# Mamba layer: where the pieces of the ternary weights are loaded and summed

### What does this kernel compute?

```python
x = x + mamba(layernorm(x))      # A: rms norm, projection, conv, scan, gate, output projection
x = x + ternary_ffn(layernorm(x))  # B
x = x + linear_attention(layernorm(x))  # C
x = x + int8_ffn(layernorm(x))   # D

def mamba(x):
    xn = x * rsqrt(mean(x*x) + eps) * norm_scale
    gate, ssm_in, dt_raw, B, C = split(xn @ w_in)
    h = silu(conv_bias + sum(conv_weight[k] * xp[:, k:k+T] for k in range(4)))
    dt = softplus(dt_raw + dt_bias)
    # recurrence over time, 32 heads of 64, 64 states: s = exp(A dt) s + B dt h ; y = C s
    return x + (y * silu(gate)) @ w_out

def ternary(w):                  # B's weights W1, W2
    scale = max(mean(abs(w)), 1e-8)
    return clip(round(w / scale), -1, 1)
```

### Which lines change?

The pieces get two buffers of their own instead of three shared ones. To make room, `cvt` uses the memory of `eb`, and `rms` and `var` that of `t1`. In each of the four tiles ten pieces are loaded and summed in the scan (one sum after steps 3, 6, ... 30) and six beside the output projection: after the tile's last gate and the norm scales of the next tile. The waits that kept the scan and the pieces apart go.

```diff
@@ -85,13 +85,12 @@
     xn = P.sb("xn", [128, KC * TILE], BF16)
     mean = P.sb("mean", [128, TILE], F32)
-    var = P.sb("var", [128, TILE], F32)
     rstd = P.sb("rstd", [128, TILE], F32)
-    rms = P.sb("rms", [128, TILE], F32)
     ptmp = [P.sb(f"ptmp{i}", [128, TILE], F32) for i in range(2)]
     sbm = [P.sb(f"sbm{i}", [128, TILE + 4], BF16) for i in range(4)]
     halo = P.sb("halo", [128, 64], BF16)
-    cvt = [P.sb(f"cvt{i}", [128, TILE], F32) for i in range(2)]
+
+    ws = [P.sb(f"ws{i}", [128, 1024], F32) for i in range(2)]
     hb = P.sb("hb", [128, 16 * TILE], BF16)
     sg = [P.sb(f"sg{i}", [128, TILE], BF16) for i in range(NG)]
     Xd = [P.sb(f"Xd{i}", [128, 16 * 192], BF16) for i in range(2)]
@@ -121,15 +120,11 @@
     sdtb = P.sb("sdtb", [NH, 1], F32)
     negA = P.sb("negA", [NH, 1], F32)
     epsr = P.sb("epsr", [128, 1], F32)
-
-
-    U = Scope(nc, main, "pAw_")
-    X2 = U.sb("X2", [128, DI], BF16)
-    eb = [U.sb(f"eb{i}", [128, TILE], F32) for i in range(2)]
-    CE = [U.sb(f"CE{i}", [128, TILE], BF16) for i in range(4)]
-    U.close()
-    V = Scope(nc, main, "pAy_")
-    ws = [V.sb(f"ws{i}", [128, 1024], F32) for i in range(3)]
+    X2 = P.sb("X2", [128, DI], BF16)
+    CE = [P.sb(f"CE{i}", [128, TILE], BF16) for i in range(4)]
+
+    eb = [P.sb(f"eb{i}", [128, TILE], F32) for i in range(2)]
+    cvt = eb
     U = Scope(nc, main, "pAu_")
     Ef = [U.sb(f"Ef{i}", [128, TILE], F32) for i in range(4)]
@@ -138,6 +133,7 @@
     U = Scope(nc, main, "pAv_")
     xq = [U.sb(f"xq{i}", [128, TILE], BF16) for i in range(4)]
     t1 = [U.sb(f"t1_{i}", [128, TILE], F32) for i in range(2)]
+    rms, var = t1
     U.close()
     eps = G["eps"]
@@ -158,18 +154,18 @@
     S = P.sems("d_ini d_late d_x0 d_x0b d_x1 d_x2 d_x3 d_c0 d_c1 d_c2 d_c3 d_c4 d_c5 d_w0 d_w1 d_w2 d_w3 d_w4 d_w5 d_w6 d_w7 "
                "d_L v_sel v_ini a_eA v_eA a_xq p_st a_ln v_ln v_xn g_res "
                "p_pj a_pj a_cx v_cv a_cv a_dt v_dt p_ms v_ms a_bt p_gt a_gt p_hT v_X v_X2 p_sU v_st a_sb g_dec "
-               "d_s0 d_s1 d_s2 a_ws p_E a_E v_M p_y a_y g_CE v_yg p_w p_o v_o")
+               "d_s0 d_s1 a_ws p_E a_E v_M p_y a_y g_CE v_yg p_w p_o v_o")
     G["ring"] = [S["d_w%d" % k] for k in range(NS)], 16 * NU * ntiles // NS
-    def load_piece(e, i, k):
-
-        if k % 16 == 0 or k == 48:
-            e.wait_ge(S["p_y"], 32 * (i + 1))
-            e.wait_ge(S["p_sU"], 4 * (i + 1))
-        if k >= 3:
-            e.wait_ge(S["a_ws"], k - 2)
-        e.dma_start(ws[k % 3][:], G["B_piece"](k)).then_inc(S["d_s%d" % (k % 3)], 16)
+    def load_piece(e, k):
+
+        if k >= 2:
+            e.wait_ge(S["a_ws"], k - 1)
+        e.dma_start(ws[k % 2][:], G["B_piece"](k)).then_inc(S["d_s%d" % (k % 2)], 16)
+
+
+    AFTER_SCAN = {38: 10, 40: 11, 44: 12, 46: 13, 48: 14, 49: 15}
     def x_tile(i, c):
         return xr[:, c * T + i * TILE:c * T + (i + 1) * TILE]
@@ -225,11 +221,13 @@
                 if u == 24 and i + 1 < ntiles:
                     e.dma_start(xv[:, :, (i + 1) * TILE:(i + 2) * TILE],
                                 xi[:, :, (i + 1) * TILE:(i + 2) * TILE]).then_inc(S["d_x%d" % (i + 1)], 16)
-                if i > 0 and u in range(2, 18, 2):
-                    load_piece(e, i - 1, 16 * (i - 1) + 8 + (u - 2) // 2)
-                if u >= 42:
-                    for k in ([16 * i + u - 42] if i + 1 < ntiles else [48 + 2 * (u - 42), 49 + 2 * (u - 42)]):
-                        load_piece(e, i, k)
+                if u in (29, 30):
+                    load_piece(e, 16 * i + u - 29)
+                if u == 32:
+                    for k in range(2, 10):
+                        load_piece(e, 16 * i + k)
+                if u in AFTER_SCAN:
+                    load_piece(e, 16 * i + AFTER_SCAN[u])
                 if n >= NS:
                     e.wait_ge(*unit_used(n - NS))
                 e.dma_start(ring[n % NS][:], wt[u]).then_inc(S["d_w%d" % (n % NS)], 16)
@@ -261,8 +259,8 @@
         e.activation(var[:], var[:], AF.Exp, scale=-0.5).then_inc(S["a_ln"], 1)
     def sum_piece(e, k):
-        e.wait_ge(S["d_s%d" % (k % 3)], 16 * (k // 3 + 1))
-        e.activation(ws[k % 3][:], ws[k % 3][:], AF.Abs,
+        e.wait_ge(S["d_s%d" % (k % 2)], 16 * (k // 2 + 1))
+        e.activation(ws[k % 2][:], ws[k % 2][:], AF.Abs,
                      accum_out=G["acc"][:, k:k + 1]).then_inc(S["a_ws"], 1)
     def conv_silu(e, i, c):
@@ -283,8 +281,6 @@
     def exp_L(e, i, p):
         n = 16 * i + p
-        if p == 0 and i > 0:
-            e.wait_ge(S["a_ws"], 16 * i)
         e.wait_ge(S["p_E"], 48 * i + nth_eL(p) + 1)
         if n >= 2:
             e.wait_ge(S["g_CE"], n - 1)
@@ -367,8 +363,6 @@
                     e.activation(R3[:], R3[:], AF.Exp).then_inc(S["a_dt"], 1)
                 if c >= 1:
                     conv_silu(e, i, c - 1)
-                if i > 0 and c % 2 == 1:
-                    sum_piece(e, 16 * (i - 1) + 8 + c // 2)
             conv_silu(e, i, 15)
             e.wait_ge(S["p_ms"], 2 * i + 1)
             if i > 0:
@@ -389,6 +383,8 @@
                     y_out(e, i, (m - 3) // 2)
                 if m % 8 == 3 and 4 * i + m // 8 < 4 * ntiles - 1:
                     state_cast(e, i, m // 8)
+                if m % 3 == 0 and m > 0:
+                    sum_piece(e, 16 * i + m // 3 - 1)
             y_out(e, i, 15)
             for j in range(NG, 16):
                 if i + 1 < ntiles and j < NG + 8:
@@ -399,7 +395,7 @@
                 gate_silu(e, i, j)
             if i + 1 < ntiles:
                 norm_scales(e, i + 1)
-            for k in range(16 * i, 16 * i + (8 if i + 1 < ntiles else 16)):
+            for k in range(16 * i + 10, 16 * i + 16):
                 sum_piece(e, k)
@@ -497,8 +493,6 @@
         n = 4 * i + q
         if hh == 0 and n >= 1:
             e.wait_ge(S["p_sU"], n)
-        if n > 0 and q == 0 and hh == 0:
-            e.wait_ge(S["a_ws"], 16 * i)
         ed = msb[:, 128 + q * 32 + 16 * hh:128 + q * 32 + 16 * hh + 16].rearrange("p (j f) -> p j f", f=2)
         e.tensor_tensor(X2[:, 1024 * hh:1024 * hh + 1024].rearrange("p (j f c) -> p j f c", j=8, f=2), hT(q, hh),
                         bcast(ed, [128, 8, 2, 64], 3), ALU.mult).then_inc(S["v_X2"], 1)
@@ -619,8 +613,6 @@
                     e.tensor_tensor(sv, sv, bcast(msb[:, 256 + 16 * q:272 + 16 * q], [128, 16, 64], 2),
                                     ALU.mult).then_inc(S["g_dec"], 1)
                 e.wait_ge(S["a_E"], 48 * i + nth_eL(pc) + 1)
-                if pc == 0 and i > 0:
-                    e.wait_ge(S["a_ws"], 16 * i)
                 if m >= 4:
                     e.wait_ge(S["p_y"], 2 * m - 6)
                 e.tensor_tensor(CE[m % 4][:].rearrange("p (j t) -> p j t", j=4),
@@ -805,7 +797,6 @@
                                       hb[:, j * TILE:(j + 1) * TILE], start=(j == 0), stop=(j == 15))
                     op.then_inc(S["p_w" if half == 0 else "p_o"], 1)
-    V.close()
     P.close()
     return dict(sp=sp, act=act, dve=dve, pool=pool, pe=pe, end=[(S["v_o"], 8 * ntiles), (S["a_ws"], 64)])
```

### What does the profiler show before the change?

One profiled execution on the slowest core, in us unless ns is written; L12 is line 12 of the kernel. 1 busy time (PEld: TensorE's weight loads), 2 busy tenths in 40 slices (PEclk: granted clock), 3 DMA queues, 4 the chain that ended last, 5 costly groups with the idle time before them and its releaser, 6 DMA issues.

```text
span 2414.2 us, 29654 instructions; the slowest of 8 cores (2395.0 to 2414.2 us)
## 1 busy us (share of the span) xinstructions
PE 1947.3 (81%) x9174; PEld 876.9 (36%) x9354; DVE 986.3 (41%) x1474; ACT 981.9 (41%) x1571; POOL 244.2 (10%) x201
## 2 busy tenths in 40 slices
PE   3457967967877845849999996788888699999999
PEld 1123424424433412314444442233333244444444
DVE  6725576476475423561202004544655223131321
ACT  3526576576565444744141304334333321212110
POOL 5112503404223100000000000000000000000000
PEclk8767987998987877989999998889999899999999
DMA  9970650650451369995577724778000344536354
GB/s 155 134 144 10 201 185 1 189 175 30 138 169 54 91 180 227 315 311 126 180 162 197 191 88 148 100 101 140 1 1 1 105 144 153 196 135 214 118 186 146
DMA packets 105607, 334.39 MB, mean 139 GB/s; under 512 B 12680, under 2 KB 12976, under 8 KB 102320
## 3 DMA queue, kind: packets, MB, share of 16 engines
q1 hardware_dynamic: 96096, 289.80, 38.0%
q0 software_dynamic: 8736, 42.61, 13.9%
q10 hardware_dynamic: 624, 0.06, 0.0%
HBM read 349.61 MB, written 67.63 MB: 173 GB/s over the span
## 4 chain that ended last, share of the span: by engine, by line
PE 56%; DVE 12%; DMA 11%; ACT 10%; issue 8%; POOL 2%; SPq 1%; DVEq 0%; ACTq 0%; POOLq 0%
PE pD_pkm L1614 14%; PE pB_pkm L1074 7%; PE pD_pkm L1628 7%; PE pB_pkm L1059 6%; DMA pB_ws<-B_W 5%; PE pAp_bank L641 4%; PE pC_bank L1423 3%; PE pC_bank L1445 2%; PE pC_bank L1475 2%; DVE pA_cvt L476 2%; DMA A_wt_scr<-A_W 2%; DMA pAy_ws<-B_W 1%; DMA pA_ring<-A_wt_scr 1%; DMA pB_ring<-B_wt_scr 1%; PE pAp_bank L804 1%
## 5 line engine op out<-in xcount | busy, mean ns | idle before, releaser
L641 PE MATMUL pAp_bank<-pA_xn,pA_ring 128*128 128x512 bf16 x1065 | 267.6, 406 | 123.8 <-DMA pA_ring<-A_wt_scr 87.3
L1614 PE MATMUL pD_pkm<-pD_xn,pD_wu 128*128 128x512 bf16 x1506 | 332.1, 380 | 16.1 <-DVE pD_xn L874 14.5
L1059 PE MATMUL pB_pkm<-pB_xn,pB_ring 128*128 128x512 bf16 x1003 | 228.1, 384 | 53.3 <-ACT pB_hb L989 33.8
L1074 PE MATMUL pB_pkm<-pB_hb,pB_ring 128*128 128x512 bf16 x1004 | 225.3, 382 | 41.3 <-DVE xr L1034 28.7
L1614 PEld LDWEIGHTS pD_pkm<-pD_xn,pD_wu 128*128 128x128 bf16 x1536 | 150.6, 98 | 197.6 <-issue 17.6
L641 PEld LDWEIGHTS pAp_bank<-pA_xn,pA_ring 128*128 128x128 bf16 x1088 | 109.1, 103 | 274.1 <-issue 169.0
L1590 DVE TENSOR_TENSOR pD_hb<-pD_gs,pD_pkm 128x512 bf16<-128x512 bf16 x96 | 66.0, 687 | 268.3 <-PE pD_pkm L1614 252.9
L1628 PE MATMUL pD_pkm<-pD_hb,pD_wd 128*128 128x512 bf16 x752 | 165.6, 379 | 0.8
L1059 PEld LDWEIGHTS pB_pkm<-pB_xn,pB_ring 128*128 128x128 bf16 x1024 | 99.5, 99 | 181.2 <-issue 68.6
L1074 PEld LDWEIGHTS pB_pkm<-pB_hb,pB_ring 128*128 128x128 bf16 x1024 | 100.1, 98 | 165.8 <-issue 49.4
L476 DVE SCALAR_TENSOR_TENSOR pA_cvt<-pA_sbm,pA_scw,pA_cvt 128x512 f32<-128x512 bf16 x192 | 145.9, 760 | 29.7 <-ACT pA_cvt L356 11.3
(11 more groups left out here) (192 smaller groups left out, 2661.2 us busy)
## 6 DMA issues: line engine op xcount, KB each, us to landing
pA_ring<-A_wt_scr SPq DMA_DIRECT2D x200, 256.0 KB, 5.4
pB_ring<-B_wt_scr SPq DMA_DIRECT2D x96, 512.0 KB, 4.2
pD_wu<-D_wgu_scr SPq DMA_DIRECT2D x96, 512.0 KB, 4.1
pAy_ws<-B_W SPq DMA_DIRECT2D x64, 512.0 KB, 6.0
pB_ws<-B_W SPq DMA_DIRECT2D x64, 512.0 KB, 11.5
pD_wd<-D_wd_scr SPq DMA_DIRECT2D x32, 768.0 KB, 5.1
B_wt_scr<-pB_ring SPq DMA_DIRECT2D x32, 512.0 KB, 12.3
D_wgu_scr<-D_wgu POOLq DMA_DIRECT2D x4, 3072.0 KB, 32.0
```

Of the source, the lines that this page charges most:

```text
L641: op = e.matmul(dst[:, 0:TILE], ring[n % NS][:, k * 128:(k + 1) * 128], xn[:, k * TILE:(k + 1) * TILE], start=(k == 0), stop=(k == KC - 1))
L1059: op = e.matmul(pkm[(40 * i + fc) % 6][:, 0:TILE], ring[n % NS][:, (fc % 2) * 1024 + k * 128:(fc % 2) * 1024 + (k + 1) * 128], xn[i % 2][: ...
L1074: op = e.matmul(pkm[(40 * i + 32 + dm) % 6][:, 0:TILE], ring[n % NS][:, f * 128:(f + 1) * 128], hb[:, fc * TILE:(fc + 1) * TILE], start=(f ...
L1614: op = e.matmul(bank(m)[:, 0:TILE], wu[n % NU][:, half * 1024 + k * 128:half * 1024 + (k + 1) * 128], xn[i % 2][:, k * TILE:(k + 1) * TILE ...
```

### How long did it take before?

| what | before |
| --- | --- |
| time, median of 3 runs (lowest to highest) | 2421.96 us (2421.06 to 2429.34) |
| the profiled execution: its own time | 2415.71 us |
| its span (slowest core; all cores 2395.0 to 2414.2) | 2414.2 us |
| busy: PE / DVE / ACT / POOL | 1947.3 / 986.3 / 981.9 / 244.2 us |
| chain that ended last: PE / DVE / DMA / ACT / issue | 56 / 12 / 11 / 10 / 8% |
| of it: DMA of A's pieces (`pAy_ws<-B_W`) | 1% of the span |
| first and last sum of a piece, start | 264.7 and 874.0 us |
| granted PE clock, mean of a core | 0.901 to 0.908 |

### What happened to the run time?

New time over old: 0.9969, so close to no change.

| what | before | after |
| --- | --- | --- |
| median of 20 runs each (lowest to highest) | 2428.51 us (2418.38 to 2664.86) | 2419.26 us (2413.67 to 2656.53) |
| ratio, 95% interval | 1 | 0.9969 (0.9957 to 0.9981) |
| the profiled execution: its own time | 2415.71 us | 2419.89 us |
| its span, median of the 8 cores | 2407.5 us | 2408.9 us |
| busy: PE / DVE / ACT / POOL | 1947.3 / 986.3 / 981.9 / 244.2 us | 1969.5 / 988.2 / 978.9 / 243.8 us |

The kernel is 0.31% faster, about 7.5 us of 2422 (4.6 to 10.4). The longest times are runs in which the cores of a die had a lower granted clock; the ratio leaves them out.

A forecast was written before the change was run, and what follows sets the result against it. Only what lies on the Mamba layer's chain of waits was taken to count: -18 (end) - 2 (convolutions) + 14 (scans) = -6 us, about 2416 us, with a range of 2399 to 2438 us.

The forecast's parts named there:

- The end: Last output projection: sixteen pieces hold the DMA queue and delay the weights, six fit in; 18 us off.
- The gain is kept: Ternary layer after the Mamba layer: begins earlier by the 18 us, and nothing seen gives it back.
- The convolutions: Projections of tiles 1 to 3: eight sums each disappear, but VectorE sets the pace; 2 us off in all.
- The earlier output projections: Output projections of tiles 0 to 2: two sums fewer each, no part of the chain passes through them; nothing.
- The scans: Four scans, ten sums each: a sum fills idle time before the next exponential, the rest delays the loop; 14 us added.
- The price per sum: Scan loop: each of 40 sums delays it by 0.3 to 0.5 us beyond ScalarE's idle time, 12 to 20 us.
- The way to slower: Scans without slack: 40 sums cost 1.2 us each, 48 us against gain 20; 2450 us; slower by over 0.5%: 0.23.

### Why was the prediction right?

The main cause of the outcome: the change takes 15.8 us off the end of the Mamba layer, because ten of the sixteen loads no longer stand beside its last output projection, and 5.1 us off its convolutions, and the sums that now stand in the scans take 14.6 us of that back there and 1.7 us behind the last scan. The kernel is 7.5 us faster (0.9969, interval 0.9957 to 0.9981); 6 us were forecast, as a sum of the same three main terms. That the two totals lie so close is partly luck: the gain at the end was forecast 2.2 us too high and that of the convolutions 3.1 us too low, which nearly cancels.

- The end, forecast at 18 us. The claim was that sixteen pieces beside the last output projection delay the weights in the one DMA queue, and that six would not. The stretch from the last gate to the ternary layer fell from 43.6 to 27.8 us, and with ten pieces left out of the old kernel alone it fell to the same 27.8 us and the kernel by 0.78%. The size was read on core 4, where the eight additions spread over 41.96 us and now take 24.17, 17.8 us less; the median core had lost less, so that the term is 15.8 us (up to 17.6 against the two other traces with all sixteen loads, 44.8 and 45.4 us). The prediction also named the sums and the reuse of the buffers. With all sixteen sums cut to 8 columns nothing changed (44.8 us; ratio 0.9999), so it is not the time of the sums. Queue order, which the prediction gave as the way, bandwidth and the wait for one of the three buffers were not told apart.
- The gain is kept: the ternary layer and what follows take 1531 to 1537 us in all six traces, whenever they start.
- The convolutions, forecast at 2 us, gave 5.1 us. The step that was off took one row, in which ScalarE waits 1.05 us for VectorE, for the whole stage. That row stands behind a chunk without a sum. Behind the chunks with one, VectorE waited for ScalarE: 2.30 us near the start of the convolution and 0.2 us at every second chunk. With the 24 sums cut to 8 columns the three convolutions fell from 172.8 to 167.7 us, all of the gain.
- The earlier output projections, forecast at nothing, gave nothing: 33.3 us from the last gate to the next tile, with eight pieces and with six.
- The scans, forecast at +14 us, cost 14.6 us (257.3 to 271.9 us for four; up to 18.8 against the other traces with the old scans, 253.1 to 257.3 us). The claim was that a sum first eats the idle time in front of the next exponential and delays the loop by the rest. ScalarE's idle time in the scans fell by 23.3 us (97.1 to 73.8) and the scans grew by 14.6: together 37.9 us for 40 sums, 0.95 us each, which is what a sum occupies (1.06 us with its neighbours overlapping). 61% of the work went into idle time and 39% onto the path, 0.37 us per sum. With these sums cut to 8 columns, and every load and buffer as in the changed kernel, the scans are back at 255.8 us and VectorE's waits for the exponential on core 4 at 72.2 us (72.1 before, 83.5 after).
- The price per sum, forecast at 0.3 to 0.5 us for each of the 40, holds only as an average. Seven sums stand behind a state cast, where the next exponential had hardly any idle time in front of it: four at 1.05 us (step 3 of each tile) and three at 0.90 us (step 27 of the first three), 6.9 us together. The other 33 share the remaining 7.7 us, 0.23 us each. The idle time of 0.7 us per step that the price rests on was read from a window that began 5.4 us before the scan; the whole scan gives the same, (63.10 - 40.24) / 32 = 0.71 us.
- TensorE's clock had no term. Behind the last scan its first gates ran at a granted clock of 0.58 in place of 1.00, on all cores, and the last gate came 1.7 us later (21.3 in place of 19.6 us); with the short sums this was gone.
- The way to slower, each sum costing its full 1.2 us (48 us), did not come: the loop has slack at most of the places where the sums stand. And where it has none, a sum cost 1.05 us, since its read of the accumulator overlaps its neighbours.

### What carries over to other kernels?

Work that was put into the idle time of an engine in this loop of dependent steps cost its length minus the gap in front of the next step; count the gaps one by one, since here 0.6 of the work was free and 0.4 was not, although the engine idled over a third of the stage (97.1 of 257.3 us). The places differ: seven of the 40 sums, those behind a state cast, cost 6.9 of the 14.6 us. Moving these seven to other steps would save some 5 us, by an estimate from the 0.23 us that the others cost; no run tried it. Look at the last occurrence of a stage by itself: sixteen loads beside the last output projection cost 16 us more than six, while eight beside each of the earlier ones cost no more than six (33.3 us from the last gate to the next tile with either). And when two profiles of a small change stand the wrong way round, compare the stretches that the change touches, on all cores and against further traces of the same code, and not the ends.

The Trainium skill, Perfetto Trace Analysis, Optimizing Scalar/DVE Operations, says of engines that are not saturated but hold up others that "breaking up instructions may allow work to be completed sooner". The scan is such a case (ScalarE busy 49.77 of 68.90 us); no run here broke a sum up.

### What did the runs show of the hardware?

A sum over 8 columns still took 0.21 us and its read of the accumulator 0.19 us, where one over 1024 columns took 1.06 and 0.19 us: a small activation is far from free. The Trainium skill, Perfetto Trace Analysis, Optimizing Scalar/DVE Operations, gives about 93 ns of overhead for an operation of ScalarE on SBUF, and about twice that in a profile. Twice that is 0.19 us, an estimate from this page, and the 0.21 us are near it.

TensorE's granted clock in the last output projection was 0.92 on average while it waited for weights (busy 29.76 of 44 us) and 1.00, the 2.4 GHz level, when it ran without gaps. Where TensorE had its weights, in the first five additions of before, these came 3.45 us apart in both, so the clock made no part of the 15.8 us there. Between 855 and 860 us, where TensorE had been waiting, it was 0.66; whether that added to the wait is not shown.

Behind the last scan of the changed kernel it was 0.59 for 4.1 us on core 4, and eight matmuls of 512 columns came 0.43 us apart, at the 1.2 GHz level; before they came 0.22 us apart, at the 2.4 GHz level. TensorE had been busy 2.46 of the 5.20 us up to these gates after, and 2.12 of 3.70 us before.

Six traces put the noise of a stage on record: 4.2 us in the four scans together and 6 us in everything behind the Mamba layer, with the same code, and one of six with a first stage 4 to 5 us shorter. Between two profiles a change of 0.3% is only seen within its own stages.
